# Two mixture-of-experts layers around an attention: last two passes in halves, the bias adds moved, the last weighted sums on other engines

## The edit

In both layers the second products of the last two passes write their two halves of 256 rows to different banks of PSUM, and each half is signalled, copied and scattered by itself. The read-back, the weighting and the adding of rank 0 move one pass earlier on each engine, and VectorE adds before it copies out. In the first layer alone the bias adds go behind the first two `copy_in`. In the second layer the last weighted sums leave GpSimd: ScalarE weights four tiles of each quarter, VectorE weights and adds the other four and then adds ScalarE's four in one instruction.

```diff
-POOL_TILES = 2
+SPLIT = NRUN - 2
...
-                if r == 14:
+                if r == 13:
                     for v in range(NY):
                         sp.wait_ge(scattered[v], scattered_earlier + NJ * 16)
                     for q in range(4):
                         rank_rows(sp, 0, q)
...
             def scatter(r):
                 u = r % NY
-                pool.wait_ge(y_ready, r + 1)
                 for j in range(NJ):
                     n = r * NJ + j
+                    if r < SPLIT and j == 0:
+                        pool.wait_ge(y_ready, r + 1)
+                    if r >= SPLIT and j % (NJ // 2) == 0:
+                        pool.wait_ge(y_ready, r + (r - SPLIT) + j // (NJ // 2) + 1)
...
-            for q in range(0 if first else 4):
-
-                pool.wait_ge(returned[q], 32)
-                some = slice(QT * (q + 1) - POOL_TILES, QT * (q + 1))
-                scale = g.weight[:, 1, some].rearrange("p (t o) -> p t o", o=1).broadcast_to([P, POOL_TILES, D])
-                nc.gpsimd.tensor_tensor(rows[:, some, :], rows[:, some, :], scale, ALU.mult).then_inc(pool_scaled, 1)
-                pool.wait_ge(pool_scaled, q + 1)
-                nc.gpsimd.tensor_tensor(g.x[:, some, :], g.x[:, some, :], rows[:, some, :], ALU.add).then_inc(pool_summed, 1)
...
                 for j in range(NJ):
+                    dst = ps_in[u] if r >= SPLIT and j >= NJ // 2 else ps_y[u]
                     for f in range(NF):
-                        ins = nc.tensor.matmul(ps_y[u][:, j * P:(j + 1) * P], hT[:, u, f, j * P:(j + 1) * P], w2s[:, r % 4, f, :],
+                        ins = nc.tensor.matmul(dst[:, j * P:(j + 1) * P], hT[:, u, f, j * P:(j + 1) * P], w2s[:, r % 4, f, :],
                                                start=(f == 0), stop=(f == NF - 1))
+                    if r >= SPLIT and j == NJ // 2 - 1:
+                        ins.then_inc(down_done, 1)
                 ins.then_inc(down_done, 1)
...
+            def scale_last_rows(q):
+
+                act.wait_ge(returned[q], 32)
+                for t in range(QT * q + QT // 2, QT * (q + 1)):
+                    ins = nc.scalar.activation(rows[:, t, :], rows[:, t, :], ACT.Copy, scale=g.weight[:, 1, t:t + 1])
+                ins.then_inc(rows_scaled, 1)
...
-                if r >= 12:
-                    scale_rows(r - 12)
+                if 11 <= r < 15:
+                    scale_rows(r - 11)
+            for q in range(0 if first else 4):
+                scale_last_rows(q)
...
+            def copy_half_out(r, h):
+
+                n = NJ // 2
+                dve.wait_ge(down_done, r + (r - SPLIT) + h + 1)
+                dve.wait_ge(scattered[r % NY], scattered_earlier + NJ * 16 * (r // NY))
+                src = (ps_y, ps_in)[h][r % 2][:, h * n * P:(h + 1) * n * P]
+                V.tensor_copy(y[:, r % NY, h * n:(h + 1) * n, :], src.rearrange("p (j d) -> p j d", j=n)).then_inc(y_ready, 1)
...
-                for t in range(QT * q, QT * (q + 1) - POOL_TILES):
-                    ins = V.scalar_tensor_tensor(g.x[:, t, :], rows[:, t, :], g.weight[:, 1, t:t + 1],
-                                                 g.x[:, t, :], ALU.mult, ALU.add)
-                ins.then_inc(summed, 1)
+                for t in range(QT * q, QT * q + QT // 2):
+                    V.scalar_tensor_tensor(g.x[:, t, :], rows[:, t, :], g.weight[:, 1, t:t + 1], g.x[:, t, :], ALU.mult, ALU.add)
+                dve.wait_ge(rows_scaled, 4 + q + 1)
+                some = slice(QT * q + QT // 2, QT * (q + 1))
+                V.tensor_tensor(g.x[:, some, :], g.x[:, some, :], rows[:, some, :], ALU.add).then_inc(summed, 1)
...
+            if first:
+                copy_in(0)
+                copy_in(1)
             for q in range(4):
                 add_bias(q)
-            copy_in(0)
-            copy_in(1)
+            if not first:
+                copy_in(0)
+                copy_in(1)
             for r in range(NRUN):
                 if r + 2 < NRUN:
                     copy_in(r + 2)
-                copy_out(r)
+                if r >= 12:
+                    add_first(r - 12)
+                if r < SPLIT:
+                    copy_out(r)
+                else:
+                    copy_half_out(r, 0)
+                    copy_half_out(r, 1)
...
-                if r >= 13:
-                    add_first(r - 13)
-            add_first(3)
```

More of the change, by code:

```diff
@@ L214, in ffn @@
         summed = sem("group_summed")
-        pool_scaled = sem("pool_tiles_scaled")
-        pool_summed = sem("pool_tiles_summed")
         stored = sem("group_stored")
@@ L302, in _ @@
                     sp.wait_ge(summed, q + 1)
-                    sp.wait_ge(pool_summed, q + 1)
                     sp.dma_start(out[quarter(q), :, :].rearrange("n p d -> p n d"), g.x[:, quarter(q), :]).then_inc(stored, 16)
```

## The program it belongs to

```python
x = L0_attn_x                                             # (8, 512, 128)
x = x + 0.5 * ffn(layernorm(x), router_w, w1, w2, bias)   # first expert layer
x = x + attention(layernorm(x), ...)
x = x + 0.5 * ffn(layernorm(x), router_w, w1, w2, bias)   # second expert layer

def ffn(x, router_w, w1, w2, bias):                       # 8 experts, top 2, hs 128, ffn 512
    scores = softmax(xf @ router_w)
    weights, experts = top_k(scores, 2)
    for k in range(2):                                    # each rank k has its own capacity
        # each expert takes its first 512 tokens of this rank, in order of tokens
        h = gelu(einsum('ech,ehf->ecf', xe, w1), approximate=True)
        ye = einsum('ecf,efh->ech', h, w2)                # scattered back to the rows of the tokens
        out = out + y * weights[:, k][:, None]
    return out + bias
```

## The kernel as it stood

| what | us |
|---|---|
| median of 3 runs | 819.88 |
| profiled execution | 818.47 |
| its span | 816.7 |
| PE / DVE / POOL / ACT busy | 577.5 / 463.4 / 558.8 / 312.5 |
| first layer: last scatter issued at, its rows of quarter 0 asked for at | 200.24, 202.57 |
| second layer: last scatter issued at, landed after | 795.03, 2.24 |
| rows of rank 1 asked for at, first quarter used at | 797.42, 801.58 |
| last weighted sums, VectorE (24 tiles, 801.58 on) / GpSimd (8 tiles) | 9.96 / 5.83 |
| the add of a quarter of rank 0 (128x1024) on VectorE | 1.22 |
| weighting 8 tiles on ScalarE | 2.43 |
| mean granted clock, 204 to 245 / 735 to 797 | 0.65 / 0.94 |
| DMA, 801 to 807 / 807 to 809 | 290 to 293 GB/s / 146 GB/s |

### One profiled run, no edit

The page is one execution under the profiler, slowest core; times in us unless marked ns, Lnnn a source line. Parts: engine busy times, 40 slices in busy tenths (PEclk is TensorE's granted clock), DMA queues, the critical chain, the costliest instruction groups (busy, mean ns, idle before and its releaser), DMA issues. The chain is left out here.

```text
span 816.7 us, 9147 instructions
## 1 busy us (share of the span) xinstructions
PE 577.5 (71%) x2735; PEld 405.1 (50%) x2735; DVE 463.4 (57%) x1183; ACT 312.5 (38%) x610; POOL 558.8 (68%) x574
## 2 busy tenths in 40 slices
PE   4606999994476668787787878776790059999950
PEld 3604787773233435454445445554580027777740
DVE  6694212222842587888887888999868512121134
ACT  3512323361357465453645462531150122332620
POOL 1777777456368969798887989845225777776562
PEclk9999999997666699999998999999965569999985
DMA  9923545731404040405040413220121134556517
GB/s 311 405 73 116 167 129 162 209 104 40 101 0 116 0 101 16 116 1 116 1 116 8 109 31 86 53 64 1 28 76 35 51 112 140 155 150 191 147 36 209
DMA packets 79120, 83.35 MB, mean 102 GB/s; under 512 B 7540, under 2 KB 67619, under 8 KB 76000
## 3 DMA queue, kind: packets, MB, share of 16 engines
q1 hardware_dynamic: 70880, 66.49, 29.5%
q0 software_dynamic: 8192, 16.29, 5.9%
HBM read 53.90 MB, written 29.36 MB: 102 GB/s over the span
## 5 line engine op out<-in xcount | busy, mean ns | idle before, releaser
L1081 PE MATMUL att_ps_u<-att_Y_S,constants 128*128 128x256 f32 x256 | 94.4, 452 | 67.1 <-DVE att_Y_S L1633 65.8
L1081 PEld LDWEIGHTS att_ps_u<-att_Y_S,constants 128*128 128x128 f32 x256 | 41.8, 201 | 128.5 <-DVE att_Y_S L1633 125.0
L310 POOL DMA_INDIRECT dispatched_rows<-xnT,second_slot x64 | 62.3, 974 | 40.8 <-DVE second_slot L707 21.6
L319 POOL DMA_INDIRECT expert_outputs<-first_y,first_put_rows x64 | 63.7, 995 | 36.3 <-DVE first_y L807 19.4
L310 POOL DMA_INDIRECT dispatched_rows<-xnT,first_slot x64 | 62.4, 975 | 36.4 <-issue 18.9
L319 POOL DMA_INDIRECT expert_outputs<-second_y,second_put_rows x64 | 63.7, 995 | 32.5 <-issue 17.6
L1649 DVE TENSOR_TENSOR att_Y_S<-att_ps_u,att_K_bar 128x256 f32<-128x256 f32 x128 | 54.1, 422 | 51.2 <-PE att_ps_u L1081 50.5
L586 ACT ACTIVATE second_hT<-second_bank 128x512 f32<-128x512 f32 x64 | 38.2, 597 | 98.7 <-PE second_bank L448 98.7
L1081 PE MATMUL att_ps_o<-att_Z_S,constants 128*128 128x256 f32 x256 | 75.3, 394 | 0.0
L586 ACT ACTIVATE first_hT<-first_bank 128x512 f32<-128x512 f32 x64 | 38.2, 597 | 79.5 <-PE first_bank L448 79.5
L1651 DVE TENSOR_REDUCE att_ps_states<-att_Y_S 128x64 f32<-128x320 f32 x128 | 63.4, 495 | 4.4
(11 more groups left out here) (320 smaller groups left out, 1248.6 us busy)
## 6 DMA issues: line engine op xcount, KB each, us to landing
att_X_spread<-spread_columns SPq DMA_DIRECT2D x16, 1024.0 KB, 6.9
first_w<-in_L_ffn_w SPq DMA_DIRECT2D x32, 256.0 KB, 3.4
second_w<-in_L_ffn_w SPq DMA_DIRECT2D x32, 256.0 KB, 3.3
xnT<-expert_outputs SPq DMA_DIRECT2D x12, 512.0 KB, 6.9
dispatched_rows<-first_expert_rows SPq DMA_DIRECT2D x4, 1024.0 KB, 8.9
expert_outputs<-first_expert_rows SPq DMA_DIRECT2D x4, 1024.0 KB, 15.2
first_expert_rows<-dispatched_rows SPq DMA_DIRECT2D x16, 256.0 KB, 4.0
second_expert_rows<-dispatched_rows SPq DMA_DIRECT2D x16, 256.0 KB, 4.0
```

What stands on the lines that cost most here:

```text
L310: nc.gpsimd.indirect_dma_start(out=g.xe_dram, out_offset=bass.IndirectOffsetOnAxis(ap=R.slot[:, k, t:t + 1], axis=0), in_=xn[:, t, :], in_ ...
L319: nc.gpsimd.indirect_dma_start(out=g.y_dram, out_offset=bass.IndirectOffsetOnAxis(ap=put[:, n:n + 1], axis=0), in_=y[:, u, j, :], in_offse ...
L1081: return nc.tensor.matmul(out, w, x, start=start, stop=stop, skip_group_check=not (start and stop))
```

## Measured

The edit saved 1.4% of the run time.

The changed kernel takes 808.07 us (median of 4 runs, 807.91 to 809.66) against 819.47 us before (median of 4, 818.74 to 820.22): a ratio of 0.9862, 95% interval 0.9847 to 0.9876, or 11.4 us less. The profiled execution took 808.2 us, with a span of 806.2 us, 10.5 us shorter than before.

What follows compares the result with a forecast made beforehand. TensorE was taken as the limit mid-pass, unchanged; gains came from three places on the path: 2.9 + 4.4 + 1.4 = 8.7 us, so 811.2 us, range 808.0 to 814.5.

Steps and rivals of the forecast that it cites:

- Start of the first layer: First layer, before the first product: copies ahead of the bias adds start it near 66.5 instead of 69.44, 2.9 us gained.
- Ends of the passes: Last passes of both layers: the GpSimd scatter chain ends sooner, 2.2 us a layer, 4.4 us in all.
- Scattering the last two passes in halves: Between the scatters of passes 13 and 14: the first half is copied before 782.5, so the chain gains 1.7 us.
- the adds of rank 0 out of the way of the scatters: Last scatters: one takes 1.99 us instead of 0.97 beside two VectorE adds; most move out, counted as 0.5 us.
- The rows of rank 0 were to be there early enough: Read-back one pass earlier: it waits for scatters landing near 743, early enough for the pass that needs the rows.
- The attention moved with the first layer's scatters: After the first layer's passes: the attention waits for the same read-back, so the 2.2 us a layer counts there too.
- End of the second layer: Tail with VectorE's last sums: DMA moves about 290 GB/s, so only the slack can be won, 1.4 us.
- the slack after 807: Second layer's tail: the stretch after 807 where DMA engines move only 146 GB/s, priced at 1.4 us.
- GpSimd beside VectorE as a burden: Last sums, 9.96 us for 24 tiles: without GpSimd beside them and with less work, they keep up with the quarters.
- The way to a slower kernel: Some 25 us of passes at clock 0.65 instead of 0.94: 11 us longer, 822.4 us; chance of slower 0.02.

## Afterwards

### Why the prediction was right on the sign and short on the size

The measured gain is 11.4 us of 819.5. The main cause is the ends of the two layers: the last scatters leave GpSimd earlier, worth 5.0 us for both layers (ratio 0.9939 with only the last two passes in halves and the adds of rank 0 one pass earlier). Then come the last weighted sums taken from GpSimd, 3.4 us (0.9958 with only that edit), and the copies of the first two passes ahead of the bias adds, 3.0 us (0.9963 with only that edit). The product of the three is 0.9861, against 0.9862 for the whole. The prediction had 8.7 us, 811.2 us with a range of 808.0 to 814.5; 808.07 us lies just inside, which owes something to luck: two of the four runs, 807.91 and 807.94 us, lie below 808.0.

- **Start of the first layer, forecast 2.9 us: right.** The prediction read that the transposed rows lay ready while VectorE added the bias for 4.60 us. With the copies first, in the changed kernel, the first product started at 66.73 instead of 69.44, and that edit alone gave 3.0 us, with an interval of 1.9 to 4.2.
- **Ends of the passes, forecast 2.2 us a layer: the mechanism was right, the size a little low.** Scattering the last two passes in halves was to give 1.7 us and gave 1.55 in the trace of a kernel with that edit alone; the adds of rank 0 out of the way of the scatters were to give 0.5 and gave 1.02 in the same way. The two errors have opposite signs, and partly cancel in the sum. Both together took the stretch from the second product of pass 14 to the last scatter from 15.43 us to 12.86 us, in each layer, and the kernel with only these two edits was 5.0 us faster. The rows of rank 0 were to be there early enough for a read-back one pass sooner: in the first layer of the changed kernel the DMA queue waited 2.1 us for them, in the second not at all, and no matmul of the last passes waited for it. The attention moved with the first layer's scatters, as forecast: its first use of the rows came 5.33 us earlier where the last scatter came 5.30 us earlier.
- **End of the second layer, forecast 1.4 us: this is the step that failed.** The prediction held the tail to be limited by transfers at about 290 GB/s, so that only the slack after 807 could be won. The tail, from the first use of the rows to the end of the span, went from 15.1 to 11.5 us, and taking the sums from GpSimd, as the only edit, gave 3.4 us. 290 GB/s was the rate while rows were still being loaded, in both kernels, and the quarters arrived 1.7 to 1.8 us apart in both. It was no cap for the stores that are left then: in the changed kernel those went at 346 GB/s, and the kernel before had already moved 346 GB/s from 800 to 801, while its first quarters were loaded. In the kernel before, the stores waited for the sums, and the windows of 2 us from 807 on show 146, 245, 284 and 231 GB/s. The first of them, which the prediction priced, is worth 1.0 us at 290 GB/s, and the second another 0.3 us; the source of the last 0.1 us of the 1.4 stays open. The average of the tail had been 224 GB/s and became 298.
- **Why the sums got so much shorter.** The prediction named GpSimd beside VectorE as a burden, but did not carry it to the end. With all 32 tiles on VectorE and none on GpSimd they took 8.49 us; with 24 on VectorE and 8 on GpSimd, 9.96 us. The help cost more than it gave: a tile took VectorE 0.53 us or more until GpSimd's last sum ended, and about 0.27 us after it, in the trace of the kernel before. By the Trainium skill, page "SBUF — State Buffer", section "Who interferes with whom", a VectorE instruction with two inputs in SBUF and a GpSimd instruction that reads SBUF contend for a shared read port. By that rule these sums would collide, and the traces agree: 0.53 us or more a tile beside GpSimd, 0.27 us without. In the changed kernel the sums keep up with the loads, as the prediction said: they end 2.0 us after ScalarE gets the last quarter.
- **A wait that the prediction did not see.** Of the 3.6 us by which the tail is shorter, 2.6 us are VectorE's sums (9.96 to 7.32 us from first to last) and 1.0 us lies after the last store is issued: 4.76 us to the end of the span before, 3.79 after. There the kernel before waited 1.4 us for other engines after its last store had landed, and the one after 0.2 us.
- **The way to a slower kernel, passes at a granted clock of 0.65 instead of 0.94, did not come.** The mean granted clock of the last passes (735 to 797 before, 728 to 790 after) was 0.94 before and 0.97 after, that of the whole span 0.885 and 0.895. But the clock does not rise at the same point in each trace. The first product of the second layer took 4.29 us before and 5.47 us after; with only the first two copies moved it took 5.83 us, with only the adds one pass earlier 4.22 us. The change does nothing there. In the trace after, the clock was granted at 0.54 on average (near the lower level, 1.2 GHz) from 659 to 664, when TensorE had just begun after 40 us of idle time, and at 1.00 (2.4 GHz) from 664. With 0.88 us of waiting for the rows of the second pass, this is the 2 us that the profiled execution lost between 583 and 776. Whether an earlier start moves the rise of the clock stays open; the timed runs can't settle it, as the intervals of the parts leave an estimated 2 us.

### What to carry to other kernels

Before an engine is given a share of work to help another, compare the time of the other's instruction while the helper runs and without it: here 0.53 us or more against 0.27 us a tile, so that a third more work alone was faster than the shared work. Where a chain on one engine ends a stage, such as scatters of 1.28 us each, hand it the first part of its last inputs as soon as that part exists, and move what disturbs it to where it has idle time. A rate read off a loaded stretch is what was moved there, and becomes a bound only when a kernel that asks for more gets no more: here 290 GB/s stayed the rate while rows were loaded, and stores alone went at 346.

### What the runs showed of the hardware that was not expected

**The kernel's end waits for GpSimd some 7.9 us after its last instruction.** In the five runs where GpSimd ended with sums, the final wait of 0.8 or 1.4 us ended a fixed time after GpSimd's last instruction: 7.94 us before, 7.93 with the last passes in halves as the only edit, 7.93 with the first two copies ahead of the bias adds as the only edit, 7.90 with the adds of rank 0 one pass earlier as the only edit, and 7.90 with the halves and the earlier adds. It is worked out as the end of the last store's issue, plus the two waits, minus GpSimd's end; before, 811.94 + 3.1 + 1.4 - 808.50 = 7.94. GpSimd's last row and the stores in the timeline of the kernel with the earlier adds alone, and its two waits:

```profile
804.04 6.99 SPq L304 DMA_DIRECT2D out_tokens<-x_tokens  x4
...
806.61 0.72 POOL L362 TENSOR_TENSOR x_tokens<-x_tokens,xnT 128x256 f32<-128x256 f32 x1
```

```profile
SPq L165 <- DMA out_tokens<-x_tokens: 3.4, 1, 3.4
SPq L165 <- PEq L165: 1.0, 2, 0.8
```

Here 811.03 + 3.4 + 0.8 - 807.33 = 7.90. In the three runs whose last GpSimd instruction is a scatter, over 13 us before the last store is issued, the wait is 0.2 us. That GpSimd sets this end is inferred from the constant distance; no run moved GpSimd's end by itself.

**Adds with both operands in SBUF held up the issue of indirect DMAs; adds with an operand in PSUM did not.** A scatter beside two adds of 1.22 us took 1.99 us instead of 0.97, and with the adds one pass earlier as the only edit it took 0.97 again. After the change the first scatter of pass 12 took 1.80 us beside a single add that began 0.25 us ahead of it. Beside the bias adds, which read one operand from PSUM, the dispatches stayed at 0.97 us, as in this timeline of the kernel after, where the adds run from 67.40 to 72.01:

```profile
68.52 0.97 POOL L307 DMA_INDIRECT dispatched_rows<-xnT,first_slot  x1 [0.30 <-issue]
...
69.80 0.97 POOL L307 DMA_INDIRECT dispatched_rows<-xnT,first_slot  x1 [0.30 <-issue]
```

The dispatches are other indirect DMAs than the scatters, and no run changed the place of the operand by itself.
